# Products of weights moved into the first attention, and the second group's projections behind the first scores where a sample stands alone

## The chip, the core and the metric

The kernel runs on one core of one Trainium2 chip. The metric is the device time of one execution in microseconds (us). Besides, one execution was profiled: its trace gives the span from the first to the last instruction and every instruction on TensorE (PE, with the weight loads as PEld), VectorE (DVE), ScalarE (ACT), GpSimd (POOL) and the queue of SyncE (SP), which issues all DMAs here.

## The reference

Eight samples of 256 channels by 32 x 32 = 1024 tokens, all in float32, pass four blocks. In shape (norms, biases and scales left out where they add nothing):

```python
x = x + proj(attention8(group_norm(x)))              # L0: 8 heads of 32
h = group_norm(x) + pos                              # L1
s = h * sigmoid(conv1x1(silu(conv3x3(silu(conv1x1(h))))))
e = group_norm(h)
one = attention8(q=e, k=e, v=e)                      # 8 heads of 32
two = [attention1(q=s, k=e, v=e) for 2 heads of 128]
x = x + group_norm(out(ff2(silu(ff1([one, two])))))
n = group_norm(x)
x = n + proj(attention8(n))                          # L2: 8 heads of 32
x = x + out(attention1(group_norm(x)))               # L3: 1 head of 256
```

`ff2` and `out` of L1 are two linear maps in a row, as are v and the output projection of L3, and a bias of v passes a softmax unchanged. So the program multiplies these weights with one another once ("fold"): two 256 x 256 products and four bias vectors.

## The kernel before

Each sample goes through five attentions, called by kind: 0, 1, m (the two heads of 128), 2 and 3. Between two attentions of a sample stand its stages (norms, projections, convolutions, the feed-forward part), an object `Between` (L86) whose kind names the attention that it feeds. `turns` (L211) lays out the whole program as a list of slots, each an attention with the stages of another sample beside it: while sample n is in one attention, the stages of a neighbour are spread over its units. At the ends of the list some slots have no neighbour. `(None, Between)` is a slot of stages with no attention, and `(Attention, None)` an attention with no stages. There are three places where such an empty slot of kind 0, 1 or 2 is followed by its own attention with nothing beside that: at the start (kind 0, sample 0, then the first attention), before the first attention of kind 1, and before the last attention of kind 2. For brevity the text calls them the first slot, the slot of kind 1 and the slot of kind 2.

`plan` (L255) turns the slots into one list of events, `PLAN`, and every engine walks the same list and issues its part in that order (queues are in order). In an attention the event of unit u is the score of one tile of 128 keys by 512 queries, then `rest` (what is due at this unit), then the stages due before u + 1. The due times are written by hand in `stages` (L170). In a slot without an attention they only give the order.

A narrow attention (kinds 0, 1, 2) has four steps of 32 units: step s takes head group s // 2 (four heads of 32 each) and one half of the queries. Four units make an item (four heads by 128 keys). Per unit: PE multiplies (L567, `k_stack` by `q_stack`), ACT writes the exponential into `probs` (L855; a ring of three items), PE multiplies with the values (L587, per item), POOL adds the probabilities of items 1 to 5 for the sums, two heads at a time, so ten adds a step (L1200). An item's buffer is written again when PE and POOL have used it. The row of negated maxima stands as an additional row in `q_stack`; it comes from exact maxima of the high parts' product: `quad` (L642) makes four PSUM banks of scores, DVE reduces each (L958), and after 32 of them negates (L963), PE turns the result (`columns`, L660), DVE casts it (L970) and SP writes the row (`row`, L1290). The maxima of a step run a step ahead; for step 0, and the first three quads of step 1, they are stages (`narrow_start`, L165). In step 0's units the other five quads of step 1 follow, the first of them in unit 2.

q and k are split into a high part (ACT, L924, into `high_parts`) and a low part (DVE, L1103, into the staging buffer `low_parts`), and SP copies them into `k_stack` and `q_stack` (L1262 to L1288). `projections` (L120) gives a projection's two products ("q" or "k", each 512 columns of float32, which are two passes in the trace), its "out" (the high part) and its "low". PSUM has eight banks. `take` (L522) deals them out in the order in which they were given back, when the program is written; a projection's bank, a quad's and those of values and sums are held in between.

The first head group's projections, `group(0)`, come first; the copies of them, the values and the quads follow; the second's, `group(1)`, come near the end of the stages (L175, L183, L197). Before ACT writes the high part of k of group 1, it waits for the copies of group 0 (L921). SP issues the copies of group 1 in the attention (L1304), k from unit 1, q for step 2 from unit 13. Group 1 is used by quads from unit 22 and by scores from unit 64.

The fold: `fold_in` is loaded by SP's fourth DMA (L1319) into the place of `probs` (L405). PE makes the two products and 32 products of one column right at the start (L726 to L740). DVE copies the results into `ff2_ffo`, `wv3_wp3` and `folded_bias`, the last of them before its first event of the plan (L1033 to L1047). The first user is the output projection after the first attention.

Of the kernel before, what the change touches and what calls it, by code (L numbers as in the profile page):

```python
# [90 lines left out]


# [77 lines left out]
def stages(kind):  # L170
# [28 lines left out]
    else:  # L199
        out = proj("3") + norm("3", 21, 2.5, "m", "x") + values(40.1, 1.6) + \  # L200
            projections(group(0)[2:] + group(1)[2:], 64.5, 2) + projections(group(0)[:2] + group(1)[:2], 97, 1.4) + \
            each("max", WMAX, 111, 1) + [(121, "cols", 0)]
    out.sort(key=lambda e: e[0])
# [7 lines left out]
def turns():  # L211
# [28 lines left out]
    for i, (att, between) in enumerate(slots):  # L240
        if between is not None:
            between.feeds = next(a for a, _ in slots[i + 1:] if a is not None)
            between.after = ended.get(between.sample)
            assert between.feeds.sample == between.sample
        if att is not None:
            ended[att.sample] = att
# [8 lines left out]
def plan():  # L255


    behind = None
    for att, between in SLOTS:
        left = stages(between.kind) if between is not None else []  # L260
        if att is None:
# [3 lines left out]
            for _, name, i in left:  # L265
                yield name, between, i
        else:
            for u in range(att.units):
                yield "score", att, u
                if behind is not None and u < TAIL:  # L270
                    yield "rest", behind, behind.units + u
                yield "rest", att, u
                while left and left[0][0] < u + 1:
                    _, name, i = left.pop(0)
                    yield name, between, i
# [95 lines left out]
def build_program(nc, x, pos, resident, stream, fold, out):  # L371
    ctx = ExitStack()
    with ctx:
# [22 lines left out]
        HALVED = sb("halved_bias", [P, 5])  # L396
        BUF = [sb(f"act{i}", [P, CT, T]) for i in range(6)]
# [5 lines left out]
        pr_at = base[0]  # L403
        PR = sb("probs", [P, P_RING, 4, HALF])
        FOLDED = sb("fold_in", [P, FOLD_COLS], at=pr_at)  # L405
# [109 lines left out]
        def _(pe):  # L515
# [204 lines left out]
            pe.wait_ge(fold_loaded, 16)  # L720
# [5 lines left out]
            for i, (first, second) in enumerate((("ff2", "ffo"), ("wv3", "wp3"))):  # L726
                bank = take(("fold", i))
                for m in range(CT):
                    for k in range(CT):
                        ins = mm(bank[:, m * C:(m + 1) * C], folding(first)[:, k, m * P:(m + 1) * P],  # L730
                                 folding(second)[:, k, :], k == 0, k == CT - 1)
                ins.then_inc(filling(("fold", i)), 1)
            bank = take(("fold", 2))
            for i, (name, bias) in enumerate((("wp0", "bv0"), ("wp2", "bv2"), ("wp3", "bv3"), ("ffo", "bff2"))):
                for m in range(CT):
                    for k in range(CT):
                        c = CT * i + m
                        ins = mm(bank[:, c:c + 1], folding(name)[:, k, m * P:(m + 1) * P], wcol(bias, k), k == 0,
                                 k == CT - 1)
            ins.then_inc(filling(("fold", 2)), 1)  # L740

            for event, it, i in PLAN:
                if event == "score":
                    score(it, i)
                elif event == "rest":
                    rest(it, i)
                elif event == "mean":
# [184 lines left out]
        def _(dve):  # L932
# [99 lines left out]

            for i, (dst, factor) in enumerate(((FF, 0.5), (WV3, 1.0))):  # L1033

                bank = until_full(dve, ("fold", i))
                dve.tensor_scalar(dst[:, :], bank[:, :], factor, None, ALU.mult).then_inc(reading(("fold", i)), 1)
# [6 lines left out]
            bank = until_full(dve, ("fold", 2))  # L1043
            for i, name in enumerate(("bp0", "bp2", "bp3", "bffo")):
                ins = dve.tensor_tensor(BOUT[:, i, :], bank[:, CT * i:CT * i + CT], w(name), ALU.add)
            ins.then_inc(reading(("fold", 2)), 1)
            until_read(dve, ("fold", 2))  # L1047

            for event, it, i in PLAN:
                if event == "rest":  # L1050
                    rest(it, i)
                elif event == "stats":
# [393 lines left out]
```

## Time and profile before

| | |
|---|---|
| median of 3 runs | 5251.7 us (5237.88 to 5256.1) |
| the profiled execution | 5264.05 us, its span 5262.3 us |
| mean granted TensorE clock | 0.948 of full speed |
| PE busy | 4914.8 us (93%) |
| DVE busy | 3047.0 us (58%) |
| POOL busy | 2868.2 us (55%) |
| ACT busy | 2418.6 us (46%) |

How to read the rows below: a line of the timeline has the start in us from the span's start, the length in us of a run of like instructions, the engine, the line of the kernel, the operation, what it writes <- what it reads, and the count. In brackets stand the idle time of that engine just before and what ended it. SPq is SP's queue issuing DMAs. PEclk in a table of stretches is the granted clock, 1.00 for 2.4 GHz and 0.50 for 1.2 GHz.

### The profile page before, as it was taken

To read this page: it belongs to the slowest core of one execution; us is meant where nothing else is said; L and a number is where in the kernel's file an instruction comes from. 1 tells how busy PE (TensorE), PEld (TensorE's weight loads), DVE (VectorE), ACT (ScalarE), POOL (GpSimd) and SP (SyncE) were. 2 spreads that over 40 slices of the span, in tenths; PEclk is the share of its full clock that TensorE was granted. 3 is DMA by queue.
4 is the path that set the end of the run, shared out by engine and by line. 5 is a ranking of instruction groups with operands and counts; after the bars stand their busy time and mean duration, and the time that the engine had idled before them with its cause. 6 is when DMAs were issued, how large, how long until landed. Compare 5 with 4: busy or idle time off the path is not lost. (4 is left out here: it accounts for less than half of the span.)

```text
span 5262.3 us, 62946 instructions
## 1 busy us (share of the span) xinstructions
PE 4914.8 (93%) x22016; PEld 2254.5 (43%) x22016; DVE 3047.0 (58%) x5432; ACT 2418.6 (46%) x4321; POOL 2868.2 (55%) x1649
## 2 busy tenths in 40 slices
PE   7789999999999999999999999999999999999888
PEld 3325334553335533354334633346333463345424
DVE  6455666366773666636665467555666456763462
ACT  3352555435553455524555245552555425553251
POOL 3472567436664466634667357563666535764362
PEclk8899989999999998999999999899989999999988
DMA  3111212021210211102210112201122012110110
GB/s 88 27 35 46 55 37 55 16 60 45 51 37 21 75 42 40 37 26 64 55 43 20 41 49 57 49 13 47 49 51 55 7 53 57 46 46 11 30 36 12
DMA packets 103606, 221.18 MB, mean 42 GB/s; under 512 B 31104, under 2 KB 33408, under 8 KB 103168
## 3 DMA queue, kind: packets, MB, share of 16 engines
q1 hardware_dynamic: 103296, 217.16, 16.0%
q8 instruction: 181, 2.97, 0.2%
q14 instruction: 129, 1.06, 0.1%
HBM read 56.47 MB, written 8.39 MB: 12 GB/s over the span
## 5 line engine op out<-in xcount | busy, mean ns | idle before, releaser
L855 ACT ACTIVATE probs<-bank 128x512 f32<-128x512 f32 x3456 | 1934.5, 599 | 2401.5 <-PE bank L517 2279.4
L958 DVE TENSOR_REDUCE max_cols<-bank 128x1 f32<-128x512 f32 x3456 | 2191.5, 681 | 1367.4 <-PE bank L517 1360.0
L1200 POOL TENSOR_TENSOR probs_added<-probs_added,probs 128x1024 f32<-128x1024 f32 x768 | 1796.8, 2373 | 83.5 <-ACT probs L855 83.4
L517 PE MATMUL bank<-q_stack,k_stack 97*128 97x512 f32 (+1 forms) x3584 | 1674.2, 523 | 63.8 <-DVE max_cols L958 32.1
L517 PE MATMUL bank<-probs,v_tokens 128*32 128x512 f32 (+1 forms) x7168 | 1373.7, 639 | 31.5 <-ACT probs L855 29.9
L1200 POOL TENSOR_TENSOR probs_added<-probs 128x1024 f32<-128x1024 f32 x192 | 454.0, 2370 | 1042.0 <-ACT probs L855 1040.3
L517 PEld LDWEIGHTS bank<-q_stack,k_stack 97*128 97x128 f32 (+1 forms) x3584 | 665.2, 195 | 799.7 <-issue 442.6
L517 PE MATMUL bank<-act,weight_stream 128*128 128x512 f32 x1792 | 937.1, 625 | 38.6 <-ACT act L865 27.4
L1187 POOL TENSOR_TENSOR probs_added<-probs_added,probs 128x512 f32<-128x512 f32 x288 | 368.4, 1279 | 623.5 <-ACT probs L855 622.2
L517 PE MATMUL bank<-high_parts 32*128 32x512 f32 x3072 | 403.7, 513 | 120.1 <-DVE max_cols L958 82.0
L517 PEld LDWEIGHTS bank<-probs,v_tokens 128*32 128x32 f32 (+1 forms) x7168 | 317.0, 122 | 444.4 <-issue 306.2
L517 PEld LDWEIGHTS bank<-act,weight_stream 128*128 128x128 f32 x1792 | 326.2, 195 | 356.9 <-issue 316.9
L517 PEld LDWEIGHTS bank<-high_parts 32*128 32x128 f32 x3072 | 157.8, 188 | 726.4 <-issue 692.0
L517 PE MATMUL bank<-k_stack 128*128 128x512 f32 x512 | 263.1, 556 | 4.3 <-DMA neg_row<-neg_max_t 3.5
L980 DVE STREAM_TRANSPOSE sums_turned<-bank 128x512 f32<-128x512 f32 x144 | 102.1, 709 | 279.5 <-PE bank L517 279.5
L517 PE MATMUL bank<-weight_stream,act 128*128 128x256 f32 x1024 | 262.5, 384 | 0.0
L1187 POOL TENSOR_TENSOR probs_added<-probs 128x512 f32<-128x512 f32 x48 | 61.2, 1275 | 362.2 <-ACT probs L855 285.7
L517 PEld LDWEIGHTS bank<-weight_stream,act 128*128 128x128 f32 x1024 | 188.9, 189 | 73.7 <-issue 51.3
L517 PE MATMUL bank<-q_stack 128*128 128x512 f32 x512 | 205.0, 457 | 3.0 <-DMA neg_row<-neg_max_t 2.1
L517 PE MATMUL bank<-probs,ones 128*32 128x512 f32 x1536 | 202.9, 650 | 0.0
L865 ACT ACTIVATE act<-act,gn_shift,gn_scale 128x512 f32<-128x512 f32 x192 | 150.3, 810 | 61.4 <-POOL gn_shift L1218 61.0
L1103 DVE SCALAR_TENSOR_TENSOR low_parts<-bank,weights,high_parts 128x512 fp32r<-128x512 f32 x128 | 94.8, 742 | 102.6 <-ACT high_parts L924 100.9
(84 smaller groups left out, 2929.9 us busy)
## 6 DMA issues: line engine op xcount, KB each, us to landing
k_stack<-high_parts SPq DMA_DIRECT2D x384, 128.0 KB, 2.4
q_stack<-high_parts SPq DMA_DIRECT2D x768, 64.0 KB, 2.0
weight_stream<-stream_dram SPq DMA_DIRECT2D x32, 768.0 KB, 4.3
k_stack<-low_parts SPq DMA_DIRECT2D x192, 128.0 KB, 2.4
q_stack<-low_parts SPq DMA_DIRECT2D x384, 64.0 KB, 2.0
act<-x_dram SPq DMA_DIRECT2D x8, 1024.0 KB, 6.5
act<-pos_dram SPq DMA_DIRECT2D x8, 1024.0 KB, 5.8
weight_stream<-stream_dram SPq DMA_DIRECT2D x16, 512.0 KB, 3.9
```

Of the source, the lines that this page charges most:

```text
L517: return nc.tensor.matmul(dst, lhsT, rhs, start=start, stop=stop, **kw)
L855: act.activation(PR[:, m % P_RING, j, :], bank[:, :], ACT.Exp, scale=att.scale).then_inc(reading(key), 1)
L865: act.activation(act_buf(it.turn, dst)[:, t, half(nh)], act_buf(it.turn, src)[:, t, half(nh)], ACT.Identity, scale=GA[:, t:t + 1], bias=GS ...
L958: dve.tensor_reduce(cols[:, kh, j, qt:qt + 1], bank[:, :], AX.X, ALU.max).then_inc(reading(key), 1)
L980: dve.transpose(RT[:, :], bank[:, :]).then_inc(reading(key), 1)
L1103: dve.scalar_tensor_tensor(out=low, in0=bank[:, :], scalar=bias, in1=high.bitcast(F32), op0=ALU.add, op1=ALU.subtract).then_inc(reading(ke ...
L1187: pool.tensor_tensor(ADD[:, slot, :], one, two, ALU.add).then_inc(p_added, 1)
L1200: pool.tensor_tensor(ADD[:, js, :], one, two, ALU.add).then_inc(p_added, 1)
```

## The change

A `Between` gets a mark `alone`: no attention beside it, kind 0, 1 or 2, and nothing beside the attention that it feeds. `stages` leaves the second group's projections out of such a slot, and `plan` puts them into the attention that follows, at units 2 to 11 with a step of one unit per product (products due at 2 to 9, "out" and "low" of the four tiles between 4.3 and 11.3). Into the first attention it puts three more events, "fold" 0, 1 and 2, due at units 34, 38 and 42. The two products of weights and the 32 small ones are made there, and DVE reads them there. `fold_in` moves from the place of `probs` to that of two activations buffers (the fourth and half of the fifth), which are first written in the next slot. The DMA that loads it stays where it is in SP's queue.

```diff
-def stages(kind):
+def stages(kind, alone=False):
...
+    if alone:
+        out = [e for e in out if not (e[1][0] in "qk" and e[1][1:] in ("", " out", " low") and
+                                      (e[2][0] if e[1][1:] else e[2][0][0]) == 1)]
     out.sort(key=lambda e: e[0])
...
+            between.alone = att is None and between.kind in "012" and (between.feeds, None) in slots
...
-    behind = None
+    behind, last = None, None
     for att, between in SLOTS:
-        left = stages(between.kind) if between is not None else []
+        left, beside = [], between
+        if between is not None:
+            left = stages(between.kind, between.alone)
+        elif last is not None and last.alone:
+            left, beside = projections(group(1), 2, 1), last
+            if att is ATTS[0]:
+                left += [(34 + 4 * i, "fold", i) for i in range(3)]
+            left.sort(key=lambda e: e[0])
+        last = between
...
-                yield name, between, i
+                yield name, beside, i
...
-        FOLDED = sb("fold_in", [P, FOLD_COLS], at=pr_at)
+        FOLDED = sb("fold_in", [P, FOLD_COLS], at=buf_at + 3 * CT * T * 4)
...
             pe.wait_ge(loaded, 16)
-            pe.wait_ge(fold_loaded, 16)
...
-            for i, (first, second) in enumerate((("ff2", "ffo"), ("wv3", "wp3"))):
+            def fold(i):
                 bank = take(("fold", i))
+                if i < 2:
+                    first, second = (("ff2", "ffo"), ("wv3", "wp3"))[i]
+                    if i == 0:
+                        pe.wait_ge(fold_loaded, 16)
...
             for event, it, i in PLAN:
...
+                elif event == "fold":
+                    fold(i)
...
-            bank = until_full(dve, ("fold", 2))
-            for i, name in enumerate(("bp0", "bp2", "bp3", "bffo")):
-                ins = dve.tensor_tensor(BOUT[:, i, :], bank[:, CT * i:CT * i + CT], w(name), ALU.add)
-            ins.then_inc(reading(("fold", 2)), 1)
-            until_read(dve, ("fold", 2))
             for event, it, i in PLAN:
                 if event == "rest":
                     rest(it, i)
+                elif event == "fold":
+                    fold(i)
```

On DVE `fold(i)` holds the same instructions as before: one scaled copy of 512 columns each for products 0 and 1, four additions of two columns for the biases. The halving of two constants stays at DVE's start.

## Rows read from the trace of the kernel before

**Rows 1.** Timeline of all engines, the head and part of the first slot's copies

```profile
1.25 0.45 SPq L1317 DMA_DIRECT2D weights<-resident_dram  x1
...
12.29 5.25 PE L517 MATMUL bank<-fold_in 128*128 128x256 f32 x16 [12.29 <-DMA fold_in<-fold_dram]
...
17.38 3.63 PE L517 MATMUL bank<-weights,fold_in 128*128 128x1 f32 x32
...
21.50 2.47 DVE L1062 BATCH_NORM_STATS2 stats<-act 128x6 f32<-128x512 f32 x4
...
49.24 1.22 SPq L1288 DMA_DIRECT2D q_stack<-high_parts  x2
```

**Rows 2.** DMA issues of the first 30 us: count, KB each, us from issue to landing

```profile
act<-x_dram SPq DMA_DIRECT2D x1, 1024.0 KB, 5.0
...
weights<-resident_dram SPq DMA_DIRECT2D x1, 364.5 KB, 5.4
```

**Rows 3.** Timeline of all engines, end of the first slot and start of the first attention

```profile
59.06 9.19 PE L517 MATMUL bank<-act,weight_stream 128*128 128x512 f32 x16
63.00 0.19 DVE L963 TENSOR_REDUCE neg_max<-max_cols 128x16 f32<-128x32 f32 x1
...
68.09 0.27 PE L660 MATMUL bank<-weights,neg_max 128*16 128x128 f32 x1
...
69.43 0.74 DVE L1103 SCALAR_TENSOR_TENSOR low_parts<-bank,weights,high_parts 128x512 fp32r<-128x512 f32 x1
...
76.29 0.80 PE L517 MATMUL bank<-high_parts 32*128 32x512 f32 x4 [1.69 <-DVE max_cols L958]
77.02 2.08 PE L517 MATMUL bank<-q_stack,k_stack 97*128 97x512 f32 x4
...
81.07 1.35 PE L517 MATMUL bank<-q_stack,k_stack 97*128 97x512 f32 x4
...
83.78 1.33 PE L517 MATMUL bank<-q_stack,k_stack 97*128 97x512 f32 x4
...
84.32 2.07 ACT L855 ACTIVATE probs<-bank 128x512 f32<-128x512 f32 x4 [0.65 <-PE bank L517]
84.61 9.38 POOL L1200 TENSOR_TENSOR probs_added<-probs_added,probs 128x1024 f32<-128x1024 f32 x4
```

**Rows 4.** PE by stretch: length, busy us (instructions), granted clock, DMA share, GB/s

```profile
74.00:76.00 2.00, 0.61 (x1) 0.50 0.98 219
...
80.00:82.00 2.00, 2.00 (x16) 0.93 0.44 107
```

**Rows 5.** Timeline of all engines, first attention, start of its second step

```profile
110.96 1.70 PE L517 MATMUL bank<-q_stack,k_stack 97*128 97x512 f32 x4 [0.78 <-DVE max_cols L958]
...
114.02 1.33 PE L517 MATMUL bank<-q_stack,k_stack 97*128 97x512 f32 x4
...
114.50 9.40 POOL L1200 TENSOR_TENSOR probs_added<-probs_added,probs 128x1024 f32<-128x1024 f32 x4
```

**Rows 6.** Timeline of all engines, slot of kind 1 and its attention

```profile
247.87 1.99 PE L517 MATMUL bank<-weight_stream,act 128*128 128x256 f32 x8
248.03 16.83 DVE L958 TENSOR_REDUCE max_cols<-bank 128x1 f32<-128x512 f32 x28 [1.76 <-PE bank L517]
...
268.44 1.57 ACT L924 ACTIVATE high_parts<-bank 128x512 fp32r<-128x512 f32 x3 [14.09 <-DMA q_stack<-high_parts]
...
281.08 0.80 PE L517 MATMUL bank<-high_parts 32*128 32x512 f32 x4 [1.69 <-DVE max_cols L958]
...
289.40 4.71 POOL L1200 TENSOR_TENSOR probs_added<-probs_added,probs 128x1024 f32<-128x1024 f32 x2
```

**Rows 7.** Timeline of all engines, slot of kind 2 and the last narrow attention

```profile
4988.62 16.32 DVE L958 TENSOR_REDUCE max_cols<-bank 128x1 f32<-128x512 f32 x27
...
5025.39 0.80 PE L517 MATMUL bank<-high_parts 32*128 32x512 f32 x4 [1.75 <-DVE max_cols L958]
...
5033.83 4.72 POOL L1200 TENSOR_TENSOR probs_added<-probs_added,probs 128x1024 f32<-128x1024 f32 x2
```

More of the change, by code:

```diff
@@ L90, in __init__ @@
         self.kind, self.turn, self.sample = kind, turn, sample
+        self.alone = False
 QUARTERS = [(t, nh) for nh in range(NH) for t in range(CT)]
@@ L274, in plan @@
                     _, name, i = left.pop(0)
-                    yield name, between, i
+                    yield name, beside, i
             assert not left, (between.kind, left)
@@ L396, in build_program @@
         HALVED = sb("halved_bias", [P, 5])
+        buf_at = base[0]
         BUF = [sb(f"act{i}", [P, CT, T]) for i in range(6)]
@@ L402, in build_program @@
         HIS = sb("high_parts", [P, 2, 2, T], F32R)
-        pr_at = base[0]
         PR = sb("probs", [P, P_RING, 4, HALF])
-        FOLDED = sb("fold_in", [P, FOLD_COLS], at=pr_at)
+        FOLDED = sb("fold_in", [P, FOLD_COLS], at=buf_at + 3 * CT * T * 4)
         STG = sb("low_parts", [P, 2, T], F32R)
@@ L724, in folding @@
                 return FOLDED[:, a:a + n].rearrange("p (k n) -> p k n", n=C)
-            for i, (first, second) in enumerate((("ff2", "ffo"), ("wv3", "wp3"))):
+            def fold(i):
                 bank = take(("fold", i))
[L728 to L731, printed above, removed]
-                ins.then_inc(filling(("fold", i)), 1)
[L733 to L740, printed above, removed]
+                if i < 2:
+                    first, second = (("ff2", "ffo"), ("wv3", "wp3"))[i]
+                    if i == 0:
+                        pe.wait_ge(fold_loaded, 16)
+                    for m in range(CT):
+                        for k in range(CT):
+                            ins = mm(bank[:, m * C:(m + 1) * C], folding(first)[:, k, m * P:(m + 1) * P],
+                                     folding(second)[:, k, :], k == 0, k == CT - 1)
+                else:
+                    for n, (name, bias) in enumerate((("wp0", "bv0"), ("wp2", "bv2"), ("wp3", "bv3"), ("ffo", "bff2"))):
+                        for m in range(CT):
+                            for k in range(CT):
+                                c = CT * n + m
+                                ins = mm(bank[:, c:c + 1], folding(name)[:, k, m * P:(m + 1) * P], wcol(bias, k),
+                                         k == 0, k == CT - 1)
+                ins.then_inc(filling(("fold", i)), 1)
             for event, it, i in PLAN:
@@ L1030, in rest, with fold @@
                     columns(att, s)
-            for i, (dst, factor) in enumerate(((FF, 0.5), (WV3, 1.0))):
+            def fold(i):
                 bank = until_full(dve, ("fold", i))
-                dve.tensor_scalar(dst[:, :], bank[:, :], factor, None, ALU.mult).then_inc(reading(("fold", i)), 1)
+                if i < 2:
+                    dst, factor = ((FF, 0.5), (WV3, 1.0))[i]
+                    ins = dve.tensor_scalar(dst[:, :], bank[:, :], factor, None, ALU.mult)
+                else:
+                    for n, name in enumerate(("bp0", "bp2", "bp3", "bffo")):
+                        ins = dve.tensor_tensor(BOUT[:, n, :], bank[:, CT * n:CT * n + CT], w(name), ALU.add)
+                ins.then_inc(reading(("fold", i)), 1)
             a, _ = AT["sa2"]
```

## Prediction

> **What bounds the kernel now.** I read the page first: TensorE (PE) is busy nearly everywhere, so most slots, in which one sample's attention runs beside another sample's stages, are full. The change leaves those alone. It touches three places where a sample has nobody beside it: the start, the stages before the first attention of kind 1, and the stages before the last attention of kind 2. So I read the timeline of all engines there.
>
> The head. PE's first work is the products of weights, and they start when their load lands, 12.29 us [rows 1]. The small products end at 21.01 (17.38 + 3.63), VectorE (DVE) writes the folded bias, and only then, at 21.50, reads the first statistics [rows 1]. All that follows in the first slot hangs on that. The two loads that the statistics need had landed long before: the resident weights, issued at 1.25 [rows 1], took 5.4 us, and x, issued ahead of them, 5.0 [rows 2].
>
> The end of an empty slot. The maxima of the first 512 queries are 32 reductions on DVE, 0.60 us each (28 in 16.83) [rows 6]. They end at 63.0, but PE turns the negated maxima only at 68.09, as 16 passes of the second group's projections, begun at 59.06, stand before that in its queue [rows 3]. In the other two slots it is worse: ScalarE (ACT) can't write the high part of k of group 1 until the copies of group 0 have left the staging buffer (14.09 us of waiting for a DMA) [rows 6]; DVE's low part waits for ACT, and maxima stand behind that low part. DVE stops after 28 maxima in one slot [rows 6], after 27 in the other [rows 7].
>
> The attention itself. With nobody beside it, a step of a narrow attention is paced by GpSimd (POOL): ten adds of 2.35 us (four in 9.38), back to back from the third on [rows 3]. The fourth add is my mark: what comes later than it moves with it. It starts at 86.96 (84.61 + 2.35) [rows 3], 291.75 and 5036.19 [rows 6, 7]. I measure it from the fourth quad of maxima of step 1 (the mark quad), at 76.29, 281.08 and 5025.39: the distance is 10.67, 10.67 and 10.80 us [rows 3, 6, 7].
>
> **The head without the products.** DVE waits for the resident weights (1.25 + 5.4 = 6.65), halves two constants as before, and starts the statistics at about 7.2 instead of 21.50: **-14.3 us**. Norm, projections, copies and maxima keep their distances. Bounds: if the loads in flight held the statistics until the fold load had landed (12.29), the gain were 9.2; more than 14.8 is excluded, as the weights have to land. I take 14.3, since both landings are measured with all five loads in flight, and all five stay.
>
> **The fold in the first attention's slots 34, 38 and 42.** Each of the two products is 8 passes of 256 columns, 8 in 1.99 us at full clock [rows 6], so 4.0; the 32 small passes cost 3.63 [rows 1]. Together 7.6, less the one wait of 0.78 that PE has before unit 39 [rows 5]: the score of unit 43, now at 114.02, starts 6.8 us later, at 120.8. From a score's start to the end of its exponential it is 1.14 (84.32 - 83.78 + 0.60) [rows 3], so its add starts at 121.95 instead of 116.85 (114.50 + 2.35) [rows 5]: **+5.1**; POOL's waits take up the rest. DVE's three reads wait in its queue for PE, and the turning of the sums stands behind the first; that is about 2 us late, which PE's own 2 cover. Bounds: 4 (small passes quicker) to 8.9 (the head's mix of clocks, 5.25 + 3.63 [rows 1], none of it hidden). Nothing reads the products before the next slot.
>
> **The second group in units 2 to 11, three times.** Per attention 16 passes, four ACT writes, four DVE low parts of 0.74 [rows 3] and 24 copies on SP move behind the first scores. Two things follow.
>
> First, the mark quad comes earlier, as DVE runs through. Start, in the time scale of before: the turn comes at about 63.25 instead of 68.09 (4.85), one low part between the early maxima is gone (0.74), and turn and quad run at half clock (0.45 lost): 71.15 instead of 76.29, 5.14 earlier [rows 3]. Kind 1: 248.03 + 36 x 0.601 (a fourth of the early maxima stands before the cast) + 0.4 for negation and cast + 7 x 0.605 = 274.3, with 0.2 to react 274.5, instead of 281.08, 6.6 earlier [rows 6]. Kind 2: 4988.62 + 36 x 0.6044 + 0.4 + 4.24 = 5015.0, so 5015.1 instead of 5025.39, 10.3 earlier [rows 7].
>
> Second, the fourth add comes later after the mark quad, as PE is then without a pause. A pass of 512 columns takes 0.85 us at half clock and 0.43 at full: four slow and twelve quick make 8.6 of the 9.19 that the 16 took, five slow ones 9.0 [rows 3]. In this stretch the granted clock is 0.50 and then 0.93 at 80 to 82 us, with dense work from 76.29 [rows 3, 4], so I let some 3.8 us run slow: mark quad 0.73 (to 77.02), three passes at 0.85 (2.55), a score at 0.52. The rest at full clock: 13 passes at 0.43 (5.59), and two rounds of four scores, values and a quad, 2.71 each (81.07 to 83.78) [rows 3], 5.42. Together 14.8, with 0.9 from the last score's end to its add 15.7, instead of 10.7. POOL's own chain would start its fourth add 0.7 us before that, so PE decides.
>
> The sums: start 71.15 + 15.7 = 86.85 against 86.96, **-0.1**. Kind 1: 290.2 against 291.75, **-1.55**. Kind 2: 5030.8 against 5036.19, **-5.4**. What the early end of the maxima gives, the dense units take back, wholly in the first slot and half in the last. Bounds for what each attention takes back: 0 (all of it in PE's waits) to 10.5 (all 16 passes slow: 13 x 0.42 = 5.5 more). I take 5.0, since PE's list then has no wait left to fill.
>
> Queues. ACT's four writes stand between exponentials that PE delivers slower than ACT takes them. DVE's four maxima are 2.4 of the 2.71 of a round, and the moved passes stretch the rounds, so the low parts fit. SP is longer: it waits from unit 1 for k of group 1 (about 9 us after the mark quad, by the prices above), then issues 24 copies at 0.61 (two in 1.22) [rows 1] and one load of weights, some 15 us, and the row of step 1 stands behind them, out at about 96. It has to be there for unit 32, whose buffer POOL's tenth add gives free near 103 (84.61 + 8 x 2.35) [rows 3]. Taken as 0, up to 2 in one attention.
>
> A rule speaks against the change. The rows show the clock at 0.50 just before the mark quad [rows 4]. The Trainium skill, "TensorE: Matmul & The Clock Gate", section "Loop structure matters more than you think", says that long waits between bursts of matmuls leave TensorE at its slow clock, and the empty slots lose just such filler. By that rule alone every moved pass would be slow and the whole come out near no change; by the rows, -16.
>
> **Sum.** -14.3 + 5.1 - 0.1 - 1.55 - 5.4 = -16.2. The profiled execution took 5264.05 us and would take 5247.8; the median shown, 12 lower, becomes **5235.5**. A measurement of this kernel can tell about 0.3%, 15.8 us, from no change: my sum lies on that edge.
>
> **Rivals.**
> - *The moved work is hidden.* If the second group fits into PE's waits for DVE, the fourth add keeps its distance to the mark quad, and the slots give 5.1 + 6.6 + 10.3 = 22: -14.3 + 5.1 - 22 = -31, 5220.5. For it: PE waits 1.69 us just before the mark quad [rows 3]. Against: those waits lie ahead of the units to which the work goes.
> - *The clock stays low* through units 2 to 11: 3 x 5.5 more, 5252, no change. For it: 0.50 at 74 to 76 [rows 4]. Against: it rose in this very stretch with less work in it.
> - *Banks, and slower.* Of eight PSUM banks the values hold one, a quad up to four, and each projection keeps its own until DVE's low part. If scores are left without a bank, each tile runs alone: two products at half clock 3.40, ACT 0.5 (three in 1.57) [rows 6], DVE 0.74, links 0.3, so 4.9 each and 19.8 instead of 8.1; three times 11.7 makes +35, total +19: 5271. It passes the bound if PE loses more than 10.7 us per attention beyond my sum. Against: at unit 6, the fullest, I count 7 held, and one is given back in each unit.
> - *The head is not shortened as said*, the statistics waiting until about 12.3: -11, 5240.6.
>
> **How the numbers follow.** My sum 0.55, within 4 us either way, so 0.30 faster and 0.25 within the bound; hidden 0.20, faster; low clock 0.12 and head 0.08, within; banks 0.05, slower. Faster 0.50, same 0.45, slower 0.05. The range 5222 to 5250 takes my sum with its bounds, half of the hidden case and part of the low clock.
>
> **What would show it.** First statistics near 7.2; the turn right behind the 32nd maximum; DVE without its stops of several us in the slots of kinds 1 and 2; the fold's add of unit 43 some 5 us further from the end of step 0; from mark quad to fourth add near 15.7 in all three attentions. The sum is wrong if that distance stays near 11 or passes 20, if the first statistics start later than 8, or if the row of step 1 arrives after PE could have used it.

## The result and the profile after

The changed kernel took 5229.8 us (median of 15 runs, 5210.7 to 5253.9), the kernel before beside it 5244.7 us (15 runs, 5232.8 to 5267.1). The ratio is 0.9965, 95% interval 0.9948 to 0.9981: 15 us faster, where 16.2 were forecast. The forecast time, 5235.5 us, stood on a median of three runs (5251.7), 7.0 us above that of 15, so the time missed by 5.7 us where the difference missed by 1.3. Over this and two later series the changed kernel has 33 runs with a median of 5227.3 us; the kernel before has 87 beside the experiments (three series of 29), with a median of 5245.0.

The execution profiled after took 5253.86 us (span 5252.1), that of before 5264.05 (5262.3): the spans differ by 10.2 us only. To see where, I cut both at marks that both have: the first statistics on DVE and the POOL instructions that write `rstd`, one per norm, counted from the program's start. The fourth and the 46th bound the middle, whose instructions are the same in both kernels. Timeline of POOL after, the fourth and the 46th:

```profile
430.00 0.70 POOL L1237 TENSOR_TENSOR rstd<-var_eps,power 128x2 f32<-128x2 f32 x1
...
4959.26 0.70 POOL L1237 TENSOR_TENSOR rstd<-var_eps,power 128x2 f32<-128x2 f32 x1
```

Lengths of the stretches, from such rows of both traces (us):

| stretch | before | after | difference | forecast |
|---|---|---|---|---|
| start to first statistics | 21.50 | 7.15 | -14.35 | -14.3 |
| from there to the second `rstd` (first slot, first attention) | 184.59 | 189.55 | +4.96 | +5.0 |
| second to third `rstd` | 15.67 | 15.66 | 0 | 0 |
| third to fourth (rest of the slot of kind 1, its attention) | 221.07 | 217.65 | -3.4 | -1.55 |
| fourth to 46th: the middle | 4519.88 | 4529.26 | +9.4 | 0 |
| 46th to the end (slot of kind 2, its attention, the last one) | 299.55 | 292.81 | -6.7 | -5.4 |

The touched stretches (all but the middle) went from 742.4 to 722.8 us, by -19.6; the middle gave back 9.4 in this execution. The kernel before has this one profile only, the changed kernel two more (below), in which the first attention's stretch is 3.0 and 1.5 us longer than here.

**The head and the first slot.** Timelines of DVE and PE after:

```profile
6.75 0.28 DVE L1067 TENSOR_SCALAR weights<-weights 128x224 f32<-128x224 f32 x1 [6.75 <-DMA weights<-resident_dram]
7.15 2.47 DVE L1087 BATCH_NORM_STATS2 stats<-act 128x6 f32<-128x512 f32 x4
...
49.05 0.19 DVE L984 TENSOR_REDUCE neg_max<-max_cols 128x16 f32<-128x32 f32 x1
49.39 0.37 PE L676 MATMUL bank<-weights,neg_max 128*16 128x128 f32 x1 [4.21 <-DVE neg_max L984]
...
57.41 0.80 PE L533 MATMUL bank<-high_parts 32*128 32x512 f32 x4 [1.69 <-DVE max_cols L979]
58.13 2.08 PE L533 MATMUL bank<-act,weight_stream 128*128 128x512 f32 x2
59.22 1.42 PE L533 MATMUL bank<-q_stack,k_stack 97*128 97x512 f32 x1
60.43 1.91 PE L533 MATMUL bank<-act,weight_stream 128*128 128x512 f32 x2
...
63.38 0.80 PE L533 MATMUL bank<-q_stack,k_stack 97*128 97x512 f32 x1
64.02 1.02 PE L533 MATMUL bank<-act,weight_stream 128*128 128x512 f32 x2
```

The statistics wait for the resident weights and for nothing else [rows 1, 2]. The turn (L676) stands 0.34 us behind the negation, PE has idled 4.21 us before it, and no pass of the second group stands in between; before it came 5.09 us later than the negation [rows 3]. Before, the 16 passes of the second group had raised the granted clock there to 1.00 (64 to 72 us); after, without them, it is 0.50 in every stretch from 40 to 62 us. The mark quad is the row at 57.41, and behind it the moved passes alternate with scores. The lengths of neighbouring rows overlap, so they are read from start to start: two passes and a score take 2.30 us first (58.13 to 60.43), and 1.09 later (67.82 to 68.91). The granted clock in stretches of the same place (the last numbers of a row are the clock, the DMA share and GB/s):

```profile
56.00:58.00 2.00, 0.59 (x4) 0.32 (x4) 1.86 (x4) 0.36 (x1) 0.00 (x0) 0.50 0.00 0
...
62.00:64.00 2.00, 2.00 (x5) 1.05 (x4) 0.00 (x0) 1.17 (x2) 0.00 (x0) 0.68 0.00 0
64.00:66.00 2.00, 2.00 (x12) 0.54 (x10) 0.75 (x1) 1.29 (x3) 1.11 (x1) 1.00 0.00 0
```

The clock stays at 0.50 for some 5.9 us behind the mark quad; 3.8 were forecast.

**The fold in the first attention.** Timelines of POOL and PE after, the fourth add of step 0, the fold, the fourth add of step 1:

```profile
73.84 16.41 POOL L1225 TENSOR_TENSOR probs_added<-probs_added,probs 128x1024 f32<-128x1024 f32 x7 [0.45 <-ACT probs L876]
...
88.08 0.96 PE L533 MATMUL bank<-q_stack,k_stack 97*128 97x512 f32 x3 [0.59 <-DMA q_stack<-neg_max_t]
...
92.98 1.99 PE L533 MATMUL bank<-fold_in 128*128 128x256 f32 x8
...
99.04 1.99 PE L533 MATMUL bank<-fold_in 128*128 128x256 f32 x8 [0.74 <-DVE max_cols L979]
...
103.67 3.73 PE L533 MATMUL bank<-weights,fold_in 128*128 128x1 f32 x32
...
108.45 16.39 POOL L1225 TENSOR_TENSOR probs_added<-probs_added,probs 128x1024 f32<-128x1024 f32 x7 [1.81 <-ACT probs L876]
```

The distance from the mark quad to the fourth add is 73.84 - 57.41 = 16.43 us, before 10.67 [rows 3]; 15.7 was forecast. From there to the fourth add of the next step it is 34.62 us, before 29.90: +4.7 for the fold, of which 0.59 is the wait for the row of step 1.

**The slots of kinds 1 and 2.** Timelines of DVE, PE and POOL after, kind 1 first:

```profile
238.02 19.23 DVE L979 TENSOR_REDUCE max_cols<-bank 128x1 f32<-128x512 f32 x32 [1.76 <-PE bank L533]
...
264.38 0.80 PE L533 MATMUL bank<-high_parts 32*128 32x512 f32 x4 [0.84 <-DVE max_cols L979]
...
279.76 16.41 POOL L1225 TENSOR_TENSOR probs_added<-probs_added,probs 128x1024 f32<-128x1024 f32 x7 [0.45 <-ACT probs L876]
...
5012.13 0.80 PE L533 MATMUL bank<-high_parts 32*128 32x512 f32 x4 [1.31 <-DVE max_cols L979]
...
5027.60 16.40 POOL L1225 TENSOR_TENSOR probs_added<-probs_added,probs 128x1024 f32<-128x1024 f32 x7 [0.45 <-ACT probs L876]
```

DVE runs through its 32 maxima; before it stopped after 28 and 27 [rows 6, 7]. Counted from the norm ahead, the mark quad comes 7.3 us (kind 1) and 9.8 us (kind 2) earlier, and the distance to the fourth add is 15.38 and 15.47 us instead of 10.67 and 10.80. (In the two later profiles the mark quad is 6.6 and 6.9 us earlier for kind 1, and 8.6 in both for kind 2.) What the forecast did not hold is the next step: it is 1.5 us shorter than before in both attentions (28.4 for 29.9). A stretch of low clock at its start is gone. PE before, and PE after at the same place behind the fourth add:

```profile
305.75:309.75 4.00, 4.00 (x22) 1.05 (x25) 1.59 (x3) 1.76 (x4) 2.32 (x2) 0.59 0.36 88
```

```profile
293.76:297.76 4.00, 4.00 (x38) 1.13 (x37) 1.66 (x3) 1.75 (x4) 2.41 (x2) 1.00 0.35 85
```

PE is busy throughout both, but with 22 instructions at a granted clock of 0.59 before and 38 at 1.00 after. In the 4 us ahead PE was busy for 2.48 us before, and for all of it after, having fallen behind with the moved passes. The last narrow attention has the same pair, 0.59 (5050.2 to 5054.2 us) and 1.00 (5041.6 to 5045.6). The two go together, but not always: in every profile with the second group at units 2 to 11 this step takes 28.4 to 29.0 us, and with the group left in the slot (the kernel before, and the fold alone below) it takes 29.9 three times and 28.3 once.

### The profile page after: what moved, and what is told of

It reads as the page before. It is cut to its first block and busy times, and to the rows that moved or that the text cites. A ratio compares the mean times of both kernels' runs of the same rounds, so it can differ in the third digit from the quotient of the medians.

```text
span 5252.1 us, 62944 instructions
## 1 busy us (share of the span) xinstructions
PE 4905.3 (93%) x22016; PEld 2251.3 (43%) x22016; DVE 3047.8 (58%) x5432; ACT 2417.0 (46%) x4321; POOL 2866.7 (55%) x1649
## 5 line engine op out<-in xcount | busy, mean ns | idle before, releaser
L533 PE MATMUL bank<-probs,v_tokens 128*32 128x512 f32 (+1 forms) x7168 | 1369.7, 637 | 34.4 <-ACT probs L876 32.9
```

Source lines behind the costliest of these rows:

```text
L533: return nc.tensor.matmul(dst, lhsT, rhs, start=start, stop=stop, **kw)
```

## The experiments

Each was timed beside the kernel before. "Stretches" are those of the table above; the changed kernel, profiled twice more (below), has 189.6, 192.5 and 191.0 us in the first attention's stretch, so differences below some 3 us there are within its own spread.

| kernel | median (runs) | ratio to before, 95% | touched stretches | middle |
|---|---|---|---|---|
| the change | 5229.8 (15) | 0.9965 (0.9948 to 0.9981) | 722.8 | 4529.3 |
| fold alone | 5241.0 (12) | 0.9983 (0.9971 to 0.9994) | 735.8 | 4500.6 |
| second group alone | 5234.9 (12) | 0.9977 (0.9965 to 0.9988) | 733.1 | 4513.8 |
| fold 12 units later | 5228.2 (12) | 0.9964 (0.9951 to 0.9978) | 729.1 | 4512.5 |
| second group 10 units later | 5219.0 (6) | 0.9945 (0.9926 to 0.9965) | 725.4 | 4483.4 |
| quads three times | 5234.5 (12) | 0.9982 (0.9969 to 0.9995) | 729.7 | 4489.3 |
| fold in the norm's waits | 5230.5 (12) | 0.9974 (0.9963 to 0.9986) | 717.0 | 4517.1 |
| quads three times and fold in the norm's waits | 5228.7 (12) | 0.9980 (0.9964 to 0.9995) | 719.9 | 4501.0 |

**The two halves by themselves.** The fold alone moves, the second group stays in the slots:

```diff
-            left = stages(between.kind, between.alone)
+            left = stages(between.kind)
...
-            left, beside = projections(group(1), 2, 1), last
+            left, beside = [], last
```

> The fold alone is moved; the second group's projections stay in the empty slots. Theory (sum by stretches): first statistics at 7.15 us as in the changed kernel (14.35 earlier than before), mark quad to fourth add in the first attention back at 10.7 us, fourth add of step 0 to fourth add of step 1 34.6 (before 29.9), the slots of kinds 1 and 2 as before; in all -14.35 + 4.7, about -9.6 us, ratio 0.998. Rival 1 (POOL's slack hides the fold): step 1 stays at 29.9 and all of -14.35 remains. Rival 2 (the measured difference comes from stretches of low clock in the middle of the program): the marks don't sum to the time.

The second group alone moves, the fold stays at the start:

```diff
-            if att is ATTS[0]:
-                left += [(34 + 4 * i, "fold", i) for i in range(3)]
...
```

> The second group's projections alone are moved; the products of weights stay at the start. Theory: first statistics at 21.5 as before; statistics to mark quad 50.3 (before 54.8), mark quad to fourth add 16.4, 15.4 and 15.5 us in the three attentions, so the first attention loses 1.2 and the slots of kinds 1 and 2 gain 2.6 and 5.1 to the fourth add; about -7 to -9 us in all, ratio 0.9985. Rival 1 (the moved work is hidden and another thing made the distance longer): distances near 10.7 and -22 us. Rival 2 (the distance grows only beside the shortened head): distances near 10.7 too.

Fold alone: first statistics at 6.98 us, distances 10.81, 10.87 and 11.50 (before 10.67, 10.67 and 10.80), the step with the fold 35.48 us, 5.6 more than before. In sum the touched stretches are 6.6 us shorter, where 9.6 were expected: the first attention's stretch grew by 7.8 us, of which 5.6 lie in that step. POOL has waits in that step before (5.75 and 0.78 us), and they do not hide the fold: the waits grow. Timeline of POOL with the fold alone:

```profile
97.49 2.35 POOL L1225 TENSOR_TENSOR probs_added<-probs 128x1024 f32<-128x1024 f32 x1 [7.61 <-ACT probs L876]
102.47 2.37 POOL L1225 TENSOR_TENSOR probs_added<-probs 128x1024 f32<-128x1024 f32 x1 [2.63 <-ACT probs L876]
```

Second group alone: first statistics at 21.84, distances 16.37, 15.49 and 16.04; the first stretch 184.78 (before 184.59), the other two 3.1 and 6.7 us shorter; 9.3 in sum. So the first slot wins nothing from the second group, as the forecast's -0.1 said, and the two halves add up to 6.6 + 9.3 = 15.9, against 16.4 to 19.6 in three profiles of the change.

**The same work later.** The fold at units 46, 50 and 54 instead of 34, 38 and 42:

```diff
-                left += [(34 + 4 * i, "fold", i) for i in range(3)]
+                left += [(46 + 4 * i, "fold", i) for i in range(3)]
```

> The changed kernel with the fold at units 46, 50 and 54 instead of 34, 38 and 42. Theory (the fold costs because POOL has no backlog yet at units 34 to 43): fourth add of step 0 to fourth add of step 1 falls from 34.6 to 29.9 or less, and nothing else changes: 4.7 us less than the changed kernel, about 5225, ratio to before 0.9957. Rival (the fold's 7.6 us of PE cost the same anywhere, as PE is the bound): the fourth add is on time but the step ends as late; steps 1 and 2 together stay 64 us.

My theory fell. The fourth add of the step came in time (28.9 us behind the one before), but the next one 39.35 us behind that, 9.3 us more than before, and the first stretch is 194.4 us, longer than in each profile of the change. The two steps together took 68.2 us, where the rival said 64 and before they took 59.9. The fold behind the mark was not hidden by a backlog of POOL. Timeline of PE, the small passes in their new place, and of POOL:

```profile
111.82 5.65 PE L533 MATMUL bank<-weights,fold_in 128*128 128x1 f32 x32
...
121.39 0.80 PE L533 MATMUL bank<-high_parts 32*128 32x512 f32 x4
122.12 2.08 PE L533 MATMUL bank<-q_stack,k_stack 97*128 97x512 f32 x4
```

```profile
118.81 2.36 POOL L1225 TENSOR_TENSOR probs_added<-probs_added,probs 128x1024 f32<-128x1024 f32 x1 [2.19 <-ACT probs L876]
134.21 2.36 POOL L1225 TENSOR_TENSOR probs_added<-probs 128x1024 f32<-128x1024 f32 x1 [13.04 <-ACT probs L876]
```

POOL runs dry twice, for 2.19 and 13.04 us, and four scores behind the small passes take 2.08 us, their price at half clock [rows 3]. That clock is a good part of it: from 113 to 127 us it was 0.50 for 13.7 us in all, with PE busy in the whole of every stretch (2.00 of 2.00 us), where the two steps of before hold 6.8 us at half clock. Half clock for 6.9 us more costs about 3.4 us, an estimate, and without it the two steps would take 64.8 us, near the rival's 64. So the run shows that the fold is not free in the later place. That the place itself makes it dearer is not shown.

The second group's projections ten units later, and SP's copies of it 26 units later:

```diff
-            left, beside = projections(group(1), 2, 1), last
+            left, beside = projections(group(1), 12, 1), last
...
```

> The changed kernel with the second group's projections at units 12 to 21 instead of 2 to 11, and their copies by SP 26 units later, behind the row of step 1. Theory (PE decides up to the fourth add, POOL's backlog behind it): mark quad to fourth add falls from 16.4, 15.4 and 15.5 to 10.7 in all three, and the remaining adds stay back to back, so the steps keep their 28 to 30 us: -15 us against the changed kernel, about 5214, ratio to before 0.994. Rival (PE has no room later either): the fourth add is early but the step of the first attention grows from 30 to 34 us, and the time stays that of the changed kernel.

The distances fell to 11.42, 10.61 and 11.12 us as the theory said, and the rival was right about what it brings: the step behind it grew to 40.3 us in the first attention, which holds the fold too (the rival had 34), and to 32.9 and 33.0 in the others, and the three stretches came out at 192.0, 217.7 and 292.9 us, those of the change. Timeline of POOL in the attention of kind 1:

```profile
275.77 18.64 POOL L1227 TENSOR_TENSOR probs_added<-probs_added,probs 128x1024 f32<-128x1024 f32 x8
303.14 2.36 POOL L1227 TENSOR_TENSOR probs_added<-probs 128x1024 f32<-128x1024 f32 x1 [8.73 <-ACT probs L878]
```

Adds back to back, and then 8.73 us of waiting, where the change has 4.13. Its low median lies in the middle, and is taken up below.

**Is it the clock at the mark quad?** The score tiles of the last quads of each empty slot computed three times over, so that PE works while it waits for maxima:

```diff
-                    quad(it.feeds, *i)
+                    quad(it.feeds, *i, 3 if it.alone and (i[0] or i[1] > 4) else 1)
...
```

> The change, but in the three slots with nothing beside them the score tiles of the last quads before the mark quad and of the early quads are each computed three times into the same bank, so that TensorE is busy while it waits for the maxima. Theory (the distance from the mark quad to the fourth add grew from 10.7 to 15.4 to 16.4 us because TensorE enters the attention at half clock): the granted clock is high at the mark quad, the distances fall to 13 to 14 us, the three stretches to the next norm shorten by 2 to 3.4 us each, 6 to 10 us together. Rival (the distance is set by the moved projections' copies and writes, not by the clock): distances stay at 15.4 to 16.4 and the three stretches within 1 us of the change's. Second rival (the repeated tiles do not lift the clock, or delay the mark quad itself by what they take, about 2 us): the mark quad 1 to 3 us later, the stretches no shorter.

The second rival was right: the mark quad of the first attention came 1.2 us later than in the first profile of the change (58.57 for 57.41; the other two have 57.53 and 58.23), the distance was 16.35 us, the three stretches took 193.2, 218.8 and 295.1 us, none of them less than in the change, and the clock did not rise. Stretches of this kernel around it:

```profile
54.00:58.00 4.00, 3.26 (x15) 1.78 (x15) 4.00 (x8) 1.17 (x3) 0.00 (x0) 0.50 0.00 0
58.00:62.00 4.00, 3.43 (x8) 1.83 (x9) 3.50 (x6) 0.56 (x2) 0.00 (x0) 0.50 0.00 0
62.00:66.00 4.00, 4.00 (x9) 1.77 (x7) 0.75 (x1) 2.21 (x4) 0.03 (x1) 0.72 0.00 0
```

PE is busy in 3.26 and 3.43 of 4 us and is granted 0.50. What an attention would win with a full clock from its start was therefore not measured, and the first rival was not decided by this run.

The three profiles of the change allow an estimate, as the time at half clock behind the mark quad differs from place to place. Each cell has that time and the distance from the mark quad to the fourth add (us):

| profile | first attention | kind 1 | kind 2 |
|---|---|---|---|
| first | 5.9, 16.43 | 3.7, 15.38 | 3.9, 15.47 |
| second | 6.2, 16.59 | 3.9, 15.49 | 5.1, 16.04 |
| third | 3.5, 15.28 | 3.8, 15.43 | 5.1, 16.04 |

In all nine the distance less half of the time at half clock is 13.5 us; before, in the first attention, it is 8.7 (10.67 with 4.0 us at half clock). So the moved passes cost some 4.9 us at full clock, and a full clock from the mark quad on would be worth some 1.8 to 3.1 us in an attention. Both are estimates: no run had that clock.

**The fold where PE idles.** In the slot of kind 1 PE waits 2.5 and 5.4 us around the first norm. Only the eight small passes that the next copies need stay in the attention; the two products and 24 small passes go into these waits, and the clearing of the padded image, which overwrites part of their operands, waits for them:

```diff
+            if between.turn == 0 and between.kind == "1":
+                left += [(22, "fold", 0), (22.01, "unfold", 0), (29.5, "fold", 1), (29.55, "unfold", 1),
+                         (29.6, "fold", 3), (45.5, "unfold", 3)]
...
-                left += [(34 + 4 * i, "fold", i) for i in range(3)]
+                left += [(42, "fold", 2), (42, "unfold", 2)]
...
```

> The change with the products of weights taken apart: only the eight small passes whose sum the next slot's first copies read stay in the first attention, at the same place; the two large products and the other 24 small passes stand in the slot of kind 1 behind it, in the two idle stretches of TensorE around its first norm (2.5 and 5.4 us long there). Theory (a product costs what it adds to TensorE's own chain where TensorE is the bound, and nothing where TensorE idles): the first attention's second step falls from 34.6 us to about 30.5, the time from the first statistics to the first norm of the slot of kind 1 from 189.5 us to 185 to 186, and the stretch from that norm to the next one stays as it is within 0.5 us: 3.5 to 4.5 us in all. Rival (VectorE's and POOL's chain of the norm is delayed by the two products as much as the attention was): that stretch grows by 3 us or more and the sum stays within 1 us of the change's.

The step with the fold fell to 28.99 us (30.5 was expected), below the 29.90 of before, the first stretch to 180.9 us, and the stretch between the two norms stayed (15.21). Timeline of PE in the change and then in this kernel, the norm's matmuls (of 2 columns) and the first convolution (96 wide):

```profile
194.56 0.35 PE L533 MATMUL bank<-mean_var,weights 128*128 128x2 f32 x2 [2.50 <-DVE mean_var L1092]
...
195.91 0.36 PE L533 MATMUL bank<-dev_squared,weights 128*128 128x2 f32 x2
201.63 3.73 PE L533 MATMUL bank<-act,weights 128*96 128x512 f32 x4 [5.36 <-POOL act L1251]
```

```profile
183.19 1.89 PE L537 MATMUL bank<-fold_in 128*128 128x256 f32 x8
185.85 0.35 PE L537 MATMUL bank<-mean_var,weights 128*128 128x2 f32 x2 [0.77 <-DVE mean_var L1100]
...
187.46 3.47 PE L537 MATMUL bank<-fold_in 128*128 128x256 f32 x8
190.72 2.96 PE L537 MATMUL bank<-weights,fold_in 128*128 128x1 f32 x24
193.55 5.35 PE L537 MATMUL bank<-act,weights 128*96 128x512 f32 x8
```

The moved work fills the waits (the second product at half clock, 3.47) and the norm keeps its pace. The stretch behind, the rest of the slot and its attention, is 2.7 us longer than in the change (220.3), so 5.8 us are left of 8.7. But the median stayed: 5230.5.

Part of what the first attention wins is clock again. Stretches of the change (first and third profile) and of this kernel:

```profile
102.00:112.00 10.00, 10.00 (x64) 5.79 (x63) 4.96 (x12) 3.56 (x8) 8.19 (x4) 0.83 0.01 2
```

```profile
102.00:112.00 10.00, 10.00 (x60) 6.05 (x52) 3.94 (x10) 3.00 (x6) 7.26 (x4) 0.71 0.01 2
```

```profile
102.00:112.00 10.00, 9.99 (x63) 3.80 (x56) 8.79 (x16) 7.21 (x15) 10.00 (x6) 1.00 0.00 0
```

In all eight profiles with the 32 small passes in the first attention, the clock falls to 0.50 during them or right behind them, for 3.4 to 13.7 us, although PE stays busy. With only eight of them there and the second group at units 2 to 11 (three profiles) it stays at 1.00 from 91 to 125 us; with eight and the group ten units later (the last kernel below) it falls at 98 us. Whether the small passes bring it down is not shown, as no run moved them without the two products. With the tripled quads as well:

> The two edits together, the products in the norm's idle stretches and the quads computed three times. Theory: their gains add, 3.5 to 4.5 us in the first attention from the one and 6 to 10 us in the three attentions from the other, so the touched stretches come out 9 to 14 us shorter than the change's and the ratio to before falls to about 0.994. Rival for the second edit: only the 3.5 to 4.5 us of the first.

First stretch 182.1 us, touched stretches 719.9, 2.9 us below the change's where 9 to 14 were expected, median 5228.7; the tripled quads again brought nothing.

**The middle.** The changed kernel, the version with the fold in the norm's waits and that with the later second group were run again, the change twice:

> The changed kernel once more, nothing altered. Theory (the middle of the program, whose instructions are those of before, differs from run to run by where TensorE's half-clock stretches fall): the stretches that the change touches come out within 1.5 us of the first profile of it, the middle differs from its 4529 us by 5 us or more, and the ratio to before lies within 0.995 to 0.998. Rival (the change itself set the middle's half-clock stretches): the middle comes out within 3 us of 4529 again.

> The changed kernel a third time, on the same chip and in the same rounds as the next two. Theory (the middle of the program differs by chance of the half-clock stretches): the touched stretches are within 3.5 us of its other two profiles (722.8 and 726.0 us), the median within 8 us of 5228, and the middle is again another number than 4529 and 4504 us by some microseconds.

> The version with the products in the norm's idle stretches, again, beside the changed kernel. Theory (its 6 to 9 us in the touched stretches are real and the middle is chance): touched stretches 716 to 720 us, and its median 3 to 10 us below the changed kernel's in these rounds. Rival (what the touched stretches win is lost again in the middle, through the clock): touched stretches as much shorter, and the median within 2 us of the changed kernel's or above it, a second time.

> The version with the second group's projections ten units later, again, beside the changed kernel. Theory (its median, 10.8 us below the changed kernel's, came of few runs and of the middle): touched stretches 725 us again, median within 6 us of the changed kernel's in these rounds, the middle above 4490 us. Rival (the later place makes the middle shorter): the middle below 4490 us again and the median 8 us or more below the changed kernel's.

| kernel, profile | mean clock of the profile | touched stretches | middle | median of the series (runs) | ratio, 95% |
|---|---|---|---|---|---|
| the change, first | 0.948 | 722.8 | 4529.3 | 5229.8 (15) | 0.9965 (0.9948 to 0.9981) |
| second | 0.952 | 726.0 | 4503.7 | 5227.5 (6) | 0.9957 (0.9941 to 0.9973) |
| third | 0.957 | 724.1 | 4493.5 | 5224.2 (12) | 0.9959 (0.9941 to 0.9977) |
| fold in norms, second | 0.953 | 720.7 | 4507.5 | 5226.8 (12) | 0.9963 (0.9945 to 0.9982) |
| group later, second | 0.945 | 724.4 | 4527.0 | 5217.8 (12) | 0.9945 (0.9925 to 0.9965) |

The middle of one and the same kernel came out at 4529, 4504 and 4493 us. So the 9.4 us that the first profile lost there say nothing of the change. (The touched stretches of the second profile are 3.2 us longer than the first's, where 1.5 were expected at most.) They are PE's granted clock: summed over the middle, read in stretches of 4 us, the time at 0.50 is 373, 321 and 278 us in the three profiles. PE in the first profile of the change, and in its second at the same place of the program:

```profile
1375.00:1405.00 30.00, 30.00 (x75) 6.97 (x77) 8.68 (x16) 12.77 (x22) 4.60 (x8) 0.50 0.00 1
```

```profile
1380.00:1400.00 20.00, 19.29 (x96) 5.53 (x93) 9.09 (x16) 11.61 (x21) 5.57 (x7) 0.97 0.01 1
```

75 passes in 30 us at 0.50 in the one, 96 in 20 us at 0.97 in the other. Each run lists its mean granted clock; over the 33 runs of the change the time falls by 3.5 us for each 0.001 of it (straight line through the runs; correlation -0.85). On such lines at a clock of 0.954 the kernel before stands at 5243.2 us (87 runs) and the change at 5226.4 (33 runs): -16.8.

The later second group again had the lowest median, 5217.8, but its middle was 4527.0 in this profile, after 4483.4 in the first: the profile bears out neither that its place shortens the middle nor, by touched stretches of 725 us, a gain. Its 18 runs have a median of 5219.0 us, 8.3 below the change's; whether that is real stays open. The kernel with the fold in the norm's waits had 5226.8 beside the change's 5224.2, not the 3 to 10 us less of the theory. With both placings together, the edit of the later group (with SP's copies 26 units later) on top of the kernel of the norm's waits:

```diff
-            left, beside = projections(group(1), 2, 1), last
+            left, beside = projections(group(1), 12, 1), last
...
```

> The two edits together that each came out no slower than the change: the second group's projections ten units later, and the products of weights in the norm's idle stretches. Theory (the later projections only shift work between two steps, the products win 4 to 9 us in the first attention): touched stretches 716 to 721 us, and a median of 5212 to 5223 us beside 5245 of before, a ratio of 0.994 to 0.9955. Rival (what the products win there is lost by a lower granted clock elsewhere, as the medians of the version with them alone read): the same touched stretches and a ratio of 0.9955 to 0.9975.

Touched stretches 719.6 us, as the theory said, and 5225.2 us (12 runs, ratio 0.9960, 0.9941 to 0.9979), as the rival did. In the four series of the three kernels with the fold in the norm's waits (48 runs) the touched stretches are 717 to 721 us, 3 to 7 less than the change's mean of 724.3, and the median is 5226.6, where the change has 5227.3. Their mean granted clock is 0.9524, the change's 0.9538 (standard errors 0.0004): at 3.5 us for 0.001 that is 4.9 us, as much as they win. That the clock takes it back is what the numbers look like. The profiles do not show it: the middle is at half clock for 324 us on average in these four and in the change's three alike. So where that lower clock would lie, and why, is not shown.

## Why the forecast held, and where it did not

**The head** (-14.3): -14.35. The statistics start when the resident weights have landed, in all profiles with the fold moved between 6.93 and 7.16 us. The rival of a head not shortened as said is out.

**The fold in the first attention** (+5.1): +4.7 in the change, +5.6 alone. The prices were right (1.99 twice; 3.73 for the 3.63 taken). But the premise ahead of them, that POOL paces an attention with nobody beside it, was too strong: before, POOL already waits 5.75 and 0.78 us for ACT at the start of a step. When PE gets 7.7 us more, POOL waits longer, and in the later place too the fold was not hidden. The granted clock was no term of this sum: the 3.4 us at half clock at the start of that step before (100 to 105 us), worth about 1.7 us, are gone in the change, so at equal clock the fold cost nearer 6 us than 4.7, and the new stretch behind the small passes begins at 108 us, just ahead of the fourth add.

**The second group.** The mark quad came 4.5, 7.3 and 9.8 us earlier (forecast 5.14, 6.6 and 10.3), the distances grew to 16.43, 15.38 and 15.47 (15.7 for all). The rival "hidden" needed 10.7 to 11: it is out, and so is the clock that stays low through units 2 to 11, which would have added 5.5, and the banks, 11.7. In the first attention the time at half clock was mis-sized, 5.9 us for 3.8. By the nine places above that is 1.05 us, less 0.3 by which the rest was put too long: the 0.7 by which its distance is longer. In the third profile it was 3.5 us and the distance 15.28, so the forecast lies within the kernel's own spread. In the others the missed term is the step behind, 1.5 us each, where a low clock at its start is gone; that the denser PE is the cause is likely by the profiles above, and not shown. Up to the fourth add of that step kind 1 is 4.1 us shorter, and 3.4 of them are left at the next norm (forecast 1.55); kind 2 keeps 6.7 (5.4).

The rule of the Trainium skill that I set against the change, "TensorE: Matmul & The Clock Gate", section "Loop structure matters more than you think" (long waits between bursts leave TensorE at its slow clock), agrees with the rows for the end of the slot (0.50 from 40 to 62 us without the filler, 1.00 at 64 to 72 us with it), for the first moved passes, two in 2.08 and 1.91 us, and with the low clock at the step's start before, behind a stretch with PE busy for 2.48 of 4 us. It does not carry all 16: from 64 us on two of them took 1.02.

**The queue of SP.** The row of step 1 was put at 0 to 2 us. PE waited 0.59 us for it in the first attention. It left SP at 86.21 us, which is 100.6 in the prediction's time scale (14.35 us later), where some 96 was forecast: SP began to issue the copies 11.3 us behind the mark quad, where 9 was forecast, and took 17.5 us for them, where 15 was.

**The sum.** -16.2 stood against -19.6 (first profile), -16.4 and -18.3 (the others) in the touched stretches, and -14.9 between the first medians. The terms missed are small, and of either sign, and part of the agreement is luck. The +4.96 for the first attention's stretch (forecast +5.0) is +1.2 up to the fourth add (forecast -0.1), +4.7 for the fold (5.1), and 1.0 won back behind, which nobody forecast; in the two later profiles the same stretch is 7.9 and 6.4 us longer than before. The slots of kinds 1 and 2 gave more than was forecast, and that made up for it.

## What to carry to other kernels

Where an attention has nothing beside it, an idle engine in a row of the timeline is not yet room: work moved in on the engine that feeds it came out again for more than half of its length: 4.7 to 5.6 us for 7.7 us of products, 4.6 to 5.9 us for the second group's 16 passes (9.2 us where they were made before). What the move won, it won at the place that the work left, where the other engines' chain had been waiting behind it. And when the runs of one kernel differ by more than the edit is worth, compare the traces stretch by stretch, between instructions that both have, before asking what an edit did to the rest.

## What the runs showed of the hardware

TensorE's half clock is not only met where PE is idle. In the first profile of the change the clock fell at 1370 us, behind a stretch with PE busy for 0.60 of 2 us, and stayed at 0.50 for 34.1 us, in 30 of which (1375 to 1405 us) PE was busy throughout. In the second it fell at the same place, behind 0.51 of 2 us, and was back after 3.4 us. With the mean granted clock (correlation -0.85) the change's 33 runs range from 5210.7 to 5253.9 us, two and a half times what the change is worth. And the 32 small passes, which have one column each, took 3.63 and 3.73 us at two places and 5.65 at a third, where the clock fell to 0.50 while they ran.
